# Two attention units share one output bank, one copy and one norm

**Trace summary.** The page is one execution under the profiler, slowest core; times in us unless marked ns, Lnnn a source line. Parts: engine busy times, 40 slices in busy tenths (PEclk is TensorE's granted clock), DMA queues, the critical chain, the costliest instruction groups (busy, mean ns, idle before and its releaser), DMA issues.

```text
span 459.4 us, 9787 instructions
## 1 busy us (share of the span) xinstructions
PE 377.2 (82%) x2939; PEld 217.3 (47%) x2940; DVE 285.7 (62%) x815; ACT 253.0 (55%) x510; POOL 182.3 (40%) x307
## 2 busy tenths in 40 slices
PE   3677999998999989988989989876697999999500
PEld 0422344444444444533435454434376887778400
DVE  4566588888888888763466776855754344334162
ACT  1101467776567666567667777764524556556314
POOL 3433354555652333232220105374731444444443
PEclk9856799999799999988989999997889999999955
DMA  5472023430122113102654212010112222221152
GB/s 201 147 223 77 24 69 128 163 122 34 38 71 90 49 48 88 37 29 73 172 127 106 72 56 69 31 37 23 54 46 56 65 58 63 63 63 34 36 183 92
DMA packets 30736, 36.94 MB, mean 80 GB/s; under 512 B 4685, under 2 KB 24285, under 8 KB 30573
## 3 DMA queue, kind: packets, MB, share of 16 engines
q1 hardware_dynamic: 20840, 24.17, 17.4%
q10 hardware_dynamic: 7589, 7.65, 5.9%
q0 software_dynamic: 2272, 4.69, 3.1%
HBM read 24.55 MB, written 11.77 MB: 79 GB/s over the span
## 4 chain that ended last, share of the span: by engine, by line
PE 57%; DVE 16%; ACT 7%; issue 7%; DMA 6%; POOL 4%; SPq 1%; ACTq 0%; POOLq 0%; DVEq 0%
PE ov L605 8%; PE sc L549 6%; DVE neg_max L1283 6%; PE mT L793 5%; PE st L585 5%; PE sc L778 4%; PE st L778 4%; PE ov L598 3%; ACT probs L896 2%; DMA Q<-q_rows 2%; PE sc L552 2%; PE tb L634 2%; PE oT L615 2%; PE st L578 1%; PE st L580 1%
## 5 line engine op out<-in xcount | busy, mean ns | idle before, releaser
L1283 DVE TENSOR_REDUCE neg_max<-sc 128x1 f32<-128x384 f32 (+4 forms) x240 | 137.2, 595 | 56.6 <-PE sc L552 33.2
L896 ACT ACTIVATE probs<-st 128x512 f32<-128x512 f32 (+1 forms) x176 | 93.9, 560 | 64.6 <-PE st L585 62.5
L549 PE MATMUL sc<-K,Q 72*128 72x128 bf16 (+3 forms) x256 | 69.7, 326 | 15.0 <-DVE neg_max L1283 7.0
L1502 POOL TENSOR_SCALAR_AFFINE_SELECT probs<-probs 128x512 f32<-128x512 f32 x64 | 41.0, 642 | 84.3 <-ACT probs L896 83.6
L585 PE MATMUL st<-Q,K 75*128 75x512 bf16 (+3 forms) x256 | 66.3, 312 | 5.3 <-ACT probs L896 4.3
L1600 POOL DMA_INDIRECT y_pairs<-probs,t_at x39 | 37.2, 953 | 58.5 <-ACT probs L1014 57.2
L549 PEld LDWEIGHTS sc<-K,Q 72*128 72x128 bf16 x256 | 21.3, 100 | 60.8 <-DVE neg_max L1283 45.1
L605 PE MATMUL ov<-probs,v_unit 128*32 128x128 f32 (+3 forms) x512 | 46.8, 457 | 1.0 <-POOL probs L1502 1.0
L891 ACT ACTIVATE probs<-st 77x512 f32<-77x512 f32 x64 | 37.4, 594 | 18.3 <-PE st L580 17.7
L552 PE MATMUL sc<-causal,ident_bf 128*128 128x128 bf16 (+2 forms) x176 | 46.1, 262 | 0.0
L1375 DVE COPY t_at<-early 128x2 uint32<-128x2 uint32 x39 | 7.1, 182 | 47.7 <-PE tb L770 47.7
(11 more groups left out here) (238 smaller groups left out, 697.7 us busy)
## 6 DMA issues: line engine op xcount, KB each, us to landing
Q<-q_rows SPq DMA_DIRECT2D x32, 288.0 KB
early<-x_sorted SPq DMA_DIRECT2D x39, 65.0 KB, 1.8
probs<-y_pairs SPq DMA_DIRECT2D x8, 256.0 KB, 5.0
q_rows<-xparts SPq DMA_DIRECT2D x12, 128.0 KB, 2.6
early<-in_w_gate ACTq DMA_DIRECT2D x2, 748.0 KB, 6.0
early<-in_w_up ACTq DMA_DIRECT2D x2, 748.0 KB, 4.2
k_rows<-parts SPq DMA_DIRECT2D x3, 384.0 KB, 2.9
K<-k_rows SPq DMA_DIRECT2D x16, 72.0 KB
```

The costliest lines, as they stand in the source:

```text
L549: nc.tensor.matmul(bank[:, n * w:(n + 1) * w], Q[0:ROWS, u.k, g, i * P:(i + 1) * P], K[0:ROWS, u.k, 0:w], start=(n == 0), stop=False, skip ...
L896: nc.scalar.activation(probs[:, u.off % 2, a:a + w], bank[:, 0:w], ACT.Exp, scale=float(HD) ** -0.5).then_inc(p_ready, 1)
L1283: nc.vector.tensor_reduce(to, of, AX_X, ALU.max, negate=True).then_inc(s_used, 1)
L1502: pool.affine_select(out=diag, in_=diag, compare_op=ALU.is_ge, fill=0.0, base=0, pattern=[[0, G], [1, P]], channel_multiplier=-1).then_inc ...
```

**Starting point.**

- median of 3 runs: 461.92 us (461.91 to 463.42)
- profiled execution: its own time, its span: 461.26 us, 459.4 us
- busy in the span: PE, DVE, ACT, POOL: 377.2, 285.7, 253.0, 182.3 us
- chain that ended last, by engine: PE 57%, DVE 16%, ACT 7%, issue 7%, DMA 6%, POOL 4%
- busy from 150 to 180 us (self attention): PE, DVE, ACT: 27.84, 24.60, 18.48 us; granted clock 1.00
- busy from 180 to 210 us (self attention): PE, DVE, ACT: 28.08, 20.75, 18.93 us; granted clock 0.89
- busy from 240 to 270 us (cross attention): PE, DVE, ACT: 27.52, 20.08, 21.75 us; granted clock 0.99
- copies of `ov`, first and last start: 62.7 and 305.6 us

**Reference program.**

```python
scores = einsum('bshd,bthd->bhst', q, k) / sqrt(8)        # causal, S = 512, 16 heads
out = einsum('bhst,bthd->bshd', softmax(scores), v)       # head h uses k, v of h % 4
x = layernorm(x + out.reshape(B, S, D) @ wo)
energy = einsum('nqhd,nkhd->nhqk', q, k)                  # q from x, k = v = ctx, 77 keys, masked
out = einsum('nhqk,nkhd->nqhd', softmax(energy / sqrt(128)), v)
x = layernorm(x + out.reshape(B, S, D) @ W_out.T)
x = layernorm(x + experts(x) + shared(x))                 # top 2 of 8 experts, width 352; shared width 176
```

**Change tried.** The second unit of each pair has its V and its ones in columns 16 to 24 of `v_unit` and not in 0 to 8, and its matmuls add into the bank that the first unit has begun. A head's 32 partitions then hold the first unit's result in rows 0 to 8 and the second's in 16 to 24. After the second unit one copy, four transposes and one norm serve both. The norm writes both units' columns in one instruction, and for that the columns of `attn` in cross attention get the order of self attention, and the rows of the output weights follow on the host.

```diff
 VW = 32
+HALF_W = VW // 2
 NEG = -1e30
...
         return self.it * (BODY * per) + (self.off * per + more)
+
+    @property
+    def second(self):
+        return self.k % 2
+
+    def pairs(self, more=0):
+
+        return self.it * (BODY // 2) + (self.off // 2 + more)
...
         o_sb = sb("o_sb", [P, S])
-        recip = sb("recip", [P, QT, G])
+        recip = sb("recip", [P, QT * G, 2])
         attn = sb("attn", [P, QT, D])
...
         N_LOAD = 7
-        N_CONSTS = 10
+        N_CONSTS = 11
         X_STORE = PARTS * 16
...
                     pe.wait_ge(vu_ready, u.count(1, 1))
-                    wait(pe, o_out, u.count(1))
+                    if not u.second:
+                        wait(pe, o_out, u.pairs())
                     if isinstance(u.it, int):
...
                     last = nc.tensor.matmul(ov[n * VW:(n + 1) * VW, :], v_unit[:, u.k, n, :],
-                                            probs[:, u.off % 2, n * S:(n + 1) * S], start=True, stop=True)
+                                            probs[:, u.off % 2, n * S:(n + 1) * S], start=not u.second, stop=bool(u.second),
+                                            skip_group_check=True)
                 else:
...
                         last = nc.tensor.matmul(ov[g * VW:(g + 1) * VW, n * P:S], v_unit[:, u.k, n, :],
-                                                probs[:, u.off % 2, a:a + w], start=(n == 0), stop=(n == QT - 1),
+                                                probs[:, u.off % 2, a:a + w], start=(n == 0 and not u.second),
+                                                stop=bool(n == QT - 1 and u.second),
                                                 skip_group_check=True)
...
             def out_transpose(u):
-                pe.wait_ge(o_out, u.count(1, 1))
-                wait(pe, normed, u.count(1))
+                pe.wait_ge(o_out, u.pairs(1))
+                wait(pe, normed, u.pairs())
                 for i in range(QT):
...
                     pe.wait_ge(rot_used, B + 1)
-                pe.wait_ge(normed, n * BODY)
+                pe.wait_ge(normed, n * (BODY // 2))
                 for i in range(QT):
...
                         attn_transpose(tail.n, tail.cross)
-                    if c == (steps - 1 if old.cross else mid) and old.exists:
+                    if c == (steps - 1 if old.cross else mid) and old.exists and old.second:
                         out_transpose(old)
...
                     pe.wait_ge(p_ready, UNITS * (SELF_N + CROSS_N))
-                    pe.wait_ge(normed, 2 * UNITS)
+                    pe.wait_ge(normed, UNITS)
                 pe.wait_ge(x2_split, b + 2)
...
                             nc.scalar.copy(maxT[:, maxed.off % 2, :], mT_bf).then_inc(mT_out, 1)
-                    if c == (1 if old.cross or not now.cross else 0) and old.exists:
+                    if c == (1 if old.cross or not now.cross else 0) and old.exists and old.second:
                         act.wait_ge(pv_done, old.count(1, 1))
-                        wait(act, oT_ready, old.count(1))
+                        wait(act, oT_ready, old.pairs())
                         nc.scalar.copy(o_sb[:, :], ov[:, :]).then_inc(o_out, 1)
...
             def norm(u):
-                dve.wait_ge(oT_ready, u.count(1, 1))
-                t = oT[:, :].rearrange("p (i g n) -> p i g n", i=QT, g=G)
+                dve.wait_ge(oT_ready, u.pairs(1))
+                t = oT[:, :].rearrange("p (m a n) -> p m a n", m=QT * G, a=2)
                 nc.vector.reciprocal(recip[:, :, :], t[:, :, :, HD]).then_inc(r_done, 1)
-                dve.wait_ge(r_done, u.count(1, 1))
-                if u.k == 0:
+                dve.wait_ge(r_done, u.pairs(1))
+                if u.k == 1:
                     if not isinstance(u.it, int):
...
                         wait(dve, aT_ready, u.it + u.off // BODY)
-                if u.cross:
-                    to = attn[:, :, u.k * G * HD:(u.k + 1) * G * HD].rearrange("p i (g d) -> p i g d", g=G)
-                else:
-                    to = attn[:, :, :].rearrange("p i (g v d) -> p i g v d", g=G, v=KV)[:, :, :, u.k, :]
-                nc.vector.tensor_tensor(to, t[:, :, :, 0:HD], recip[:, :, :].unsqueeze(3).to_broadcast([P, QT, G, HD]),
+                to = attn[:, :, :].rearrange("p i (g v d) -> p (i g) v d", g=G, v=KV)[:, :, u.k - 1:u.k + 1, :]
+                nc.vector.tensor_tensor(to, t[:, :, :, 0:HD], recip[:, :, :].unsqueeze(3).to_broadcast([P, QT * G, 2, HD]),
                                         ALU.mult).then_inc(normed, 1)
...
                         (split_rows, split_x)[c - 1](n - B)
-                    if c == mid and old.exists and not old.cross:
+                    if c == mid and old.exists and old.second and not old.cross:
                         norm(old)
...
                     nc.vector.tensor_tensor(lo, flat, hi, ALU.subtract).then_inc(m_split, 1)
-                if old.exists and old.cross:
+                if old.exists and old.second and old.cross:
                     norm(old)
...
                                pattern=[[0, G], [-1, P]], channel_multiplier=1).then_inc(consts, 1)
-            pool.memset(v_unit[:, :, :, HD:VW], 0.0).then_inc(const_0, 1)
+            pool.memset(v_unit[:, :, :, :], 0.0).then_inc(const_0, 1)
             pool.wait_ge(const_0, 4)
-            pool.memset(v_unit[:, :, :, HD:HD + 1], 1.0).then_inc(consts, 1)
+            for n in range(2):
+                pool.memset(v_unit[:, n:BODY:2, :, n * HALF_W + HD:n * HALF_W + HD + 1], 1.0).then_inc(consts, 1)
             for e in range(E):
...
                 wait(pool, pv_done, u.count(1, 1 - BODY))
+                at = u.second * HALF_W
                 if u.cross:
                     if isinstance(u.it, int) and u.it == B:
-                        pool.tensor_copy(v_unit[:, u.k, :, HD:HD + 1], key_rows[:, :].unsqueeze(1).to_broadcast([P, G, 1]))
-                    pool.tensor_copy(v_unit[:, u.k, :, 0:HD],
+                        pool.tensor_copy(v_unit[:, u.k, :, at + HD:at + HD + 1], key_rows[:, :].unsqueeze(1).to_broadcast([P, G, 1]))
+                    pool.tensor_copy(v_unit[:, u.k, :, at:at + HD],
                                      ctx_sb[:, batch - B, u.k * G * HD:(u.k + 1) * G * HD].rearrange(
...
                 else:
-                    pool.tensor_copy(v_unit[:, u.k, :, 0:HD],
+                    pool.tensor_copy(v_unit[:, u.k, :, at:at + HD],
                                      v_all[:, batch, :, u.k * HD:(u.k + 1) * HD]).then_inc(vu_ready, 1)
...
         "wo": shuffled(a["L0_attn_wo"], 1),
-        "w_out": shuffled(a["L0_xattn_W_out"].T, 1),
+        "w_out": shuffled(a["L0_xattn_W_out"].T, 1).reshape(KV, G, HD, D).swapaxes(0, 1).reshape(D, D),
         "gate_w": shuffled(a["L0_ffn_gate_w"], 0),
```

**After the run.** The kernel now needs 0.71% less time.

The changed kernel takes 458.57 us (median of 15 runs, 455.08 to 461.10) against 461.91 us (458.92 to 466.42) on the same chips: ratio 0.9929, 95% interval 0.9905 to 0.9953, 3.3 us less. Timed again, beside the repeat of the kernel with its transposes put back, it gave 0.9899 (0.9859 to 0.9939). The profiled execution took 458.04 us. All ratios compare fast executions alone and so are not quotients of the medians given; an execution over 1.5% above the fastest of its kernel counts as slow, as four of ten did with the copies put back.

The account below looks back on a forecast made before the run. The prediction took TensorE to set the pace where the change acts. Transposes 4.6 plus copies 3, minus 1 for slots giving nothing back and 0.6 for wider norms, about 6 us saved: 456 us, 80% range 451.5 to 460.

Parts of the forecast that it names:

- The transposes, forecast 4.6 us: On TensorE, four transposes go in every second slot, 16 times: half of their 2% of the chain, 4.6 us saved.
- The copies, forecast 3 us: On ScalarE, 16 copies go; each ahead of an exponential TensorE awaits, 0.29 us, in two of three: 3 us saved.
- The wider norms, forecast 0.6 us: On VectorE, norms that stay grow by 0.15 us each; four on the cross-stage chain cost 0.6 us, self slots nothing.
- The 1 us taken off for slots that give nothing back: Slots paced by a batch's tail (residual, layer norm, top-2) return nothing; slots losing work are not always slow: 1 us less.
- the two large terms: Savings forecast for the dropped transposes on TensorE, 4.6 us, and the dropped copies on ScalarE, 3 us.
- What the forecast feared: Denser TensorE gets a lower clock, wider norms stand where VectorE is last: 465 us; slower by over 0.5%, chance 0.04.

**Why the prediction was right, and by what it was too high.**

Forecast: 456 us (451.5 to 460), about 6 us saved, with 0.82 for faster. Measured: 458.57 us, 3.3 us saved. It held in direction and range; three terms of its sum were mis-sized. A slot, below, is the stretch from one cast of the row maxima on VectorE to the next; there are four to a batch, and slots 1 and 3 are those that lose a finish (copy, transposes and norm).

**Where the gain is made.** It comes from self attention alone: its batches lost one copy, four transposes and one norm in every second slot, and these slots are paced by TensorE and by the exponentials that it waits for. With the pairs kept in self attention only the kernel had 0.9904 of the time before, with the pairs kept in cross attention only 1.0006. In the last self batch the slot that lost most went from 9.30 to 8.54 us. At full clock the slots of self attention give 3.1 us: the transposes 1.9 us, the copies with the dropped norms 1.6 us (0.48 + 0.22 + 0.39 + 0.49, what is left of the slots' gain with the transposes put back), less 0.4 for the wider norms (0.21 us read in one slot, and by estimate as much in the slot of the same kind that ran at a lower clock). The slots of cross attention give nothing: the transposes return 0.6 us, the wider norms take 0.46, and a cast that took 0.35 us and not 0.17 takes the rest. The net is some 3.0 us. It leaves out the handover between the stages, where the slots differ with the clock by more than that, so part of the agreement with the measured 3.3 may be chance.

**The transposes, forecast 4.6 us from their 2% of the chain, gave 2.5 us in the slots.** The forecast took a share of the chain for time that comes back. It does so only until the next thing comes last. In self attention a set of four took 0.44 us of the chain and returned 0.19 to 0.33. In cross attention the transposes stand at a slot's end, so what they cost shows in the slot after it. The set of slot 1 returned 0.28 and 0.29 us in the last two batches. In the batch before them slot 2 became 0.22 us shorter and the next one longer, as it ends with a wait for the DMA that fills Q: both slots together took that DMA's time (4.46 to 4.86 us) and 4.26 or 4.27 us in every kernel traced, with the transposes or without. The set of slot 3 returned nothing, as there TensorE waits for something that the transposes do not touch. Timeline of the kernel before, in square brackets the idle time and what ended it; the slot's cast was at 272.58:

```profile
272.29 0.60 PE L615 MATMUL oT<-ident,o_sb 128*128 128x128 f32 x4
...
273.50 0.57 ACT L935 COPY attnT<-tb 128x512 f32<-128x512 f32 x1
...
274.13 1.16 PE L634 MATMUL tb<-wout_sb,attnT 128*128 128x128 f32 x8 [0.66 <-ACT attnT L935]
```

The changed kernel, cast at 267.73:

```profile
268.65 0.57 ACT L947 COPY attnT<-tb 128x512 f32<-128x512 f32 x1
269.27 1.16 PE L646 MATMUL tb<-wout_sb,attnT 128*128 128x128 f32 x8 [1.09 <-ACT attnT L947]
```

From cast to projection it is 1.55 and 1.54 us. The 0.44 us of transposes became 0.43 us more of waiting for ScalarE's copy of the transposed attention. TensorE was busy for 27.52 of 30 us in this stage (240 to 270 us), and still its work was not what the projection waited for.

**The transposes' effect on whole executions is less than their effect on slots.** With them put back the mean of ten executions is 457.57 us at a granted clock of 0.916, against 458.08 us of 21 executions at 0.905 with the change. Among executions of one kernel the time falls by 2.2 us for 0.01 more of mean clock (122 executions of eight kernels); by this estimate, made afterwards, the transposes put back cost 1.8 us at equal clock (standard error 0.4). So the medians hide a cost, unless the transposes are themselves what held the clock up. That was not shown, and other runs speak against it: the kernel before does the same transposes and had a mean clock of 0.905 in 50 executions, as had the changed one. The Trainium skill, in "TensorE: Matmul & The Clock Gate", section "What's actually happening", says that activity releases the throttle and that the throttled state is the default. Whether these transposes do so no run here shows: with them put back the clock from 196 to 224 us was 1.00 in one profile and 0.88 in the second, without them 0.88 in both profiles of the changed kernel and 1.00 with only the copies put back.

**The copies, forecast 3 us, gave 0.9 us, or 1.6 with the dropped norms.** The mechanism was right: the copy stood ahead of an exponential that TensorE waited for. The count was wrong. The forecast let it hold in two of three of the 16 slots. It holds in slots 1 of self attention, where a copy put back cost 0.14, 0.31 and 0.48 us; in the other slots 3, and in the cross slots that could be read, it cost 0.00. The first batch's slot 3 is 0.48 us shorter beyond what its transposes gave, and whether the copy or the norm gave this was not separated, as the clock there was at half rate in the kernel with its copies put back. The slots 1 also became 0.17 us shorter in sum than the copy and the transposes, put back one at a time, account for. With all copies put back the six executions that the ratio compares had a mean of 459.2 us at a clock of 0.909, against 458.08 at 0.905; at equal clock that is 1.8 us more by the estimate above (standard error 0.5). So how much more than 0.9 us the copies are worth stays open.

**The wider norms, forecast 0.6 us in cross attention and nothing in self, cost 0.9 us in both.** A norm grew by 0.228 us, from 0.258 + 0.292 to 0.354 + 0.424, where the forecast took 0.15 by estimate. VectorE was last in the first slot of a self batch, where the layer norm of the batch before stands (12.22 to 12.43 us), and in the last slot of a cross batch, where the top-2 work waits behind it (5.15 to 5.38 us, and 5.14 again when the norm handled half of the pair). Of the 0.228 us, 0.132 us is the multiply's 128 more elements, 1.03 ns each. The Trainium skill, in "VectorE: DVE Perf Modes", section "The perf-mode tier table", gives a `tensor_tensor` with a PSUM operand the mode 1×, which is one element per cycle, and its section "Specifications" gives VectorE a clock of 0.96 GHz. By these figures, as an estimate, 128 elements would be 133 ns, and the measured growth from 292 to 424 ns agrees. So halving the number of norms halves only the part that does not grow: together they went from 32 x 0.550 = 17.6 to 16 x 0.778 = 12.4 us.

**The 1 us taken off for slots that give nothing back** was right in kind and too small: the two large terms together came to 4.1 us, not 7.6.

**What the forecast feared did not come.** It gave a slower kernel 465 us, by a lower clock and wider norms. The norms cost their 0.2 us in each slot where VectorE is last, but the mean clock was 0.905 in 21 executions after and 0.905 in 50 before.

**What cost nothing.** With a copy, transposes and a norm for every unit again, and only the shared bank, the new columns and the order of the output weights left, the ratio was 0.9978 (0.9943 to 1.0013), and the slots at full clock were those of before.

**What to carry to other kernels.**

A step's share of the chain is a ceiling of what its removal returns: ask for each place where it stands what comes last once it is gone. Here the same four transposes returned 0.3 us in one slot and nothing in another with an idle wait behind them; in a third the slot became shorter and the next one, which waits for a DMA, took it back. So measure past the next wait before you book a gain. When two small steps become one wide one, price the wide one where it will stand, since the slot that keeps it may be the one in which its engine is last. And with a clock that varies from run to run, compare slots between markers at the same granted clock, or the whole times at the same mean clock, before believing a few medians.

**What the runs showed that was not expected.**

TensorE's granted clock goes back and forth between its two levels, and where the stretches at the lower one fall differs between executions of one kernel. The last slot of the last cross batch took 7.20 us in one profile of the changed kernel, with a clock of 0.90 from 280 to 310 us, and 5.57 us in another. The ten executions with the copies put back run from 455.41 us at a mean clock of 0.919 to 465.09 us at 0.891. Such a spread is three times the change measured here, and four executions at 0.913 to 0.918 made a kernel with 2.3 us longer slots look 1.4 us faster than the changed one.

The cast of 128 x 16 row maxima at the start of the last cross slot took 0.35 us in some kernels and 0.17 in others, the same way each time a kernel was profiled twice. A change of a few tenths of a microsecond can so come back in an instruction that the edit does not touch.
